# One product of 328 columns for gate, experts' way down and second-attention values; queries and keys of two tiles issued behind the routes

## The chip, the cores and the metric

The kernel runs on one core of one Trainium2 chip. The core has a matmul engine (PE, with its weight loads listed as PEld), a vector engine (DVE), an activation engine (ACT), a general engine (POOL) and a queue for transfers (SP). They run side by side and meet through semaphores. The metric is the device time of one execution in microseconds. The kernel before takes 1327.2 us, the median of three runs (1326.29 to 1328.05).

## The reference, cut to what matters

64 images become 4096 tokens of 192 values each. Two layers follow; the change lies in the second half of the first one: a layer norm, a router over eight small low-rank experts that add to the queries, keys and values, and an attention over each image's 64 tokens.

```python
qkv_base = x @ W_qkv.T + b_qkv                       # x: normalised tokens, 192 -> 576
logits = x_flat @ W_gate.T + b_gate                  # 192 -> 8
router_probs = jax.nn.softmax(logits, axis=-1)
top_k_weights, top_k_indices = jax.lax.top_k(router_probs, 2)
a_down = jnp.einsum('td,nrd->tnr', x_flat, A)        # the experts' way down, 192 -> 8*16
expert_out = jnp.einsum('tnr,nor->tno', a_down, B_lora) * scaling
...
sparse_out = jnp.einsum('tno,tn->to', expert_out, dispatch)
qkv = qkv_base + sparse_out                          # then softmax attention and a projection
```

## The kernel before, in words

The tokens are worked off in eight steps of 512 tokens, each step as four tiles of 128 tokens (t = 0 to 3). A step does the first attention, the stage that the change touches, the second attention, a third one with bands, the embedding of the next step's tokens, and that step's first norm and queries, keys and values. The first seven steps are a loop, the eighth stands written out. After the steps come 33 pairs of images through a small expert network.

The order on each engine is written by hand: each engine has its own program, and waits on counts of semaphores. Nothing is scheduled by a planner. PSUM, where PE writes, has eight banks of 512 columns.

All products with normalised tokens go through `products` (L409). It takes each operand as a high and a low part and sums five products, so a product of N columns is five matmuls of N columns. The weights loaded into the engine are the tokens (128 columns), and what streams past them is the weight matrix (N columns).

The stage between the two attentions runs like this:

- DVE adds the first attention's output to the tokens, normalises, and splits into high and low parts, tiles 0 and 1 first, then 2 and 3 (L1143 is the last instruction for a tile).
- PE turns a pair of tiles (L511, six transposes), ACT copies them back (L847), and PE does `route` for each of the two tiles: the gate (8 columns) and the experts' way down (128 columns) as one product of 136 columns. ACT copies the result out (L947).
- Behind the routes of tiles 0 and 1, PE does `base_qk` (queries and keys, 384 columns) of both tiles; behind the routes of tiles 2 and 3 it does `base_v` (values, 192 columns) of tiles 0, 1 and 2 and `base_qk` of tile 2.
- When all four routes have been copied, DVE works out the routes (L1315 to L1321), PE turns the weighted results (L587), and ACT copies them back (L953).
- While ACT copies, PE does `base_qk` and then `base_v` of tile 3. Then it adds the experts' way up on top of the same banks (L593 for queries and keys, L594 for values), tile by tile, and DVE adds the bias and hands the tiles to the second attention.

These are the lines of PE's program between the last route and the way up:

```python
pe.wait_ge(OUT[0].added, done[3])
base_v(0)
base_v(1)
base_qk(2)
pe.wait_ge(RT.copied, done[3])
base_v(2)
...                                  # four transposes (L587), each behind RT.down of its tile
base_qk(3)
pe.wait_ge(RT.turned_copied, done[3])
base_v(3)
```

Of the kernel before, what the change touches and what calls it, by code (L numbers as in the profile page):

```python
# [79 lines left out]
def build(nc, a):  # L80
    ctx = ExitStack()
    with ctx:
        def sb(name, shape, dt=F32):
            return ctx.enter_context(nc.sbuf_tensor(name, shape, dt))
# [4 lines left out]
        def sems(prefix, names):  # L89
# [5 lines left out]
        cst = sb("cst", [128, C_END])  # L95
        causal = sb("causal", [128, BANK], BF16)
        identb = sb("identb", [128, 128], BF16)
        qkv_w = [sb(f"qkv_w{i}", [128, 4, 3 * D], F32R) for i in range(3)]
        out_w = [sb(f"out_w{i}", [128, 2, D]) for i in range(3)]
        gate_w = sb("gate_w", [128, 4, GATE], F32R)  # L100
        qkv_b = sb("qkv_b", [128, 3 * D])
        lora_up = sb("lora_up", [128, 3 * D])
        anc_k = sb("anc_k", [128, NHG, AROWS])
# [132 lines left out]
        split_w = [(qkv_raw[1], qkv_w[1]), (gate_raw, gate_w), (qkv_raw[2], qkv_w[2]), (qkv_raw[0], qkv_w[0])] \  # L236
            + [(w1_raw[:, :, n:n + FF], w1[:, :, n:n + FF]) for n in range(0, EXPERTS * FF, FF)]


# [19 lines left out]
            return at_bank({0: (4, 5, 2, 3), 1: (0, 4, 2, 6), 2: (0, 2, 4, 6)}[LN.index(s)][t], 3 * TILE)  # L259

        def lora_bank(t, k, n):

            at = (t // 2 * 2 + k) * BANK
            return ps[t % 2][:, at:at + n]

# [133 lines left out]
        def _(pe):  # L399
            def bank(t, k, n=BANK):  # L400
                return ps[t % 2][:, k * BANK:k * BANK + n]

            def tok(t):
                return slice(t * TILE, (t + 1) * TILE)

            def products(dst, act_cols, w, w_cols, stop=True):

                for n, (x_c, w_c) in enumerate(TERMS):
                    mm = pe.matmul(dst, ln_t[:, x_c, act_cols], w[:, w_c, w_cols], start=(n == 0),  # L409
                                   stop=stop and n == len(TERMS) - 1)  # L410
                return mm
# [93 lines left out]
            def norm_stage(s, work, between=None):  # L505

                for p in (0, 2):
                    for t in (p, p + 1):
                        pe.wait_ge(s.split, done[t])
                        for c in range(3):  # L510
                            mm = pe.transpose(norm_bank(s, t)[:, c * TILE:(c + 1) * TILE],  # L511
                                              ln_s[:, t, :, :].rearrange("p s n -> p (s n)")[:, c * 128:(c + 1) * 128],
                                              ident)
                        mm.then_inc(s.turned, 1)
                    if between:
                        between(p)
# [39 lines left out]
            def step(i, last):  # L556
# [6 lines left out]
                def base_qk(t):  # L563
                    products(lora_bank(t, 0, 2 * D), tok(t), qkv_w[1], slice(0, 2 * D), stop=False)

                def base_v(t):
                    products(lora_bank(t, 1, D), tok(t), qkv_w[1], slice(2 * D, 3 * D), stop=False)

                def route(t):
                    if t >= 2:  # L570
                        pe.wait_ge(RT.copied, done[t - 2])
                    products(bank(t, 3, GATE), tok(t), gate_w, slice(0, GATE)).then_inc(RT.mm, 1)
                    if t == 1:
                        base_qk(0)
                        base_qk(1)

                norm_stage(LN[1], route)

                pe.wait_ge(OUT[0].added, done[3])
                base_v(0)  # L580
                base_v(1)
                base_qk(2)
                pe.wait_ge(RT.copied, done[3])
                base_v(2)
                for t in range(GROUP):
                    pe.wait_ge(RT.down, done[t])
                    mm = pe.transpose(ps[1][:, 3 * BANK + t * TILE:3 * BANK + (t + 1) * TILE], down[:, t, :], ident)  # L587
                mm.then_inc(RT.turned, GROUP)
                base_qk(3)
                pe.wait_ge(RT.turned_copied, done[3])  # L590
                base_v(3)
                for t in range(GROUP):
                    pe.matmul(lora_bank(t, 0, 2 * D), down_t[:, t, :], lora_up[:, 0:2 * D], start=False, stop=True)  # L593
                    pe.matmul(lora_bank(t, 1, D), down_t[:, t, :], lora_up[:, 2 * D:], start=False,  # L594
                              stop=True).then_inc(AT[1].qkv, 1)
                attention(AT[1], OUT[1], out_w[1], False, laid)

                norm_stage(LN[2], project_band_qkv)
# [231 lines left out]
        def _(act):  # L830
            def bank(t, k, n=BANK):
                return ps[t % 2][:, k * BANK:k * BANK + n]
# [107 lines left out]
            def step(i, last):  # L940
# [12 lines left out]
                act.activation(down_t.rearrange("p t n -> p (t n)"), ps[1][:, 3 * BANK:],  # L953
                               ACT.Copy).then_inc(RT.turned_copied, GROUP)
                attention(AT[1], OUT[1])
                def take_features(t):
# [722 lines left out]
```

## Time and profile before

| what | us |
|---|---|
| median of three runs | 1327.2 |
| the profiled execution's own time | 1327.15 |
| its span, first to last instruction | 1324.9 |
| PE busy with matmuls | 1084.6 (82%) |
| DVE busy | 751.1 (57%) |
| ACT busy | 528.6 (40%) |
| mean granted clock of PE | 0.874 |

The profile is of one execution. Busy time counts an engine's instructions; matmuls are pipelined, so a row of matmuls ends later than the next row starts. The granted clock is 1.00 at 2.4 GHz and 0.50 at 1.2 GHz; a value between the two in a stretch is a mean over both. The chain of waits goes back from the last instruction to what released it, step by step.

### The profile page before, as it was taken

Reading aid. Unit: us, or ns where it says so; the run is one execution under the profiler, and the core shown is the slowest. Engines: PE = TensorE matmul, PEld = TensorE weight load, DVE = VectorE, ACT = ScalarE, POOL = GpSimd, SP = SyncE. Lnnn points to the kernel's source line nnn. Section 1 sums busy time; section 2 is a strip of 40 time slices with the busy share of each in tenths; the row PEclk is TensorE's granted clock in tenths of the full one; section 3 lists DMA queues with packets and bytes.
Section 4 is the critical chain, followed back from the end, with each engine's and each line's share of the span. In section 5 each row is a group of like instructions: output and inputs, shape, how many; then the busy total and the mean of one; then the engine's idle time right before and its main releaser. Section 6 shows DMA issues by size and latency. Waiting matters only on the chain.

```text
span 1324.9 us, 33821 instructions
## 1 busy us (share of the span) xinstructions
PE 1084.6 (82%) x13133; PEld 932.0 (70%) x13134; DVE 751.1 (57%) x2187; ACT 528.6 (40%) x1137; POOL 168.6 (13%) x238
## 2 busy tenths in 40 slices
PE   2787988788879987898789877978798876499997
PEld 2566866686768765886578657956696666399996
DVE  4655565647563657366736664566446654366663
ACT  2645053506351435235532543254415450055552
POOL 1102010201010111001100101010101010023332
PEclk8899799969896989789978899799868995599999
DMA  9000020002000200020001000020002000011110
GB/s 365 13 13 1 3 73 13 1 2 73 7 6 3 72 1 13 2 71 3 13 2 51 23 13 2 14 60 13 2 2 68 13 2 3 24 40 43 42 42 23
DMA packets 34206, 40.80 MB, mean 31 GB/s; under 512 B 21088, under 2 KB 30720, under 8 KB 32672
## 3 DMA queue, kind: packets, MB, share of 16 engines
q1 hardware_dynamic: 31968, 35.62, 8.5%
q0 software_dynamic: 2112, 3.25, 1.1%
q8 instruction: 109, 1.79, 0.5%
q14 instruction: 17, 0.14, 0.0%
HBM read 26.12 MB, written 6.44 MB: 25 GB/s over the span
## 4 chain that ended last, share of the span: by engine, by line
PE 56%; DVE 21%; ACT 11%; issue 6%; POOL 3%; DMA 1%; SPq 1%; DVEq 0%; POOLq 0%; ACTq 0%
PE ps L409 9%; PE ps L681 6%; PE ps L541 5%; PE ps L816 5%; PE ps L788 4%; ACT arena L875 4%; PE ps L446 3%; PE ps L416 3%; DVE row_sum L1191 3%; POOL rstd L1046 2%; PE ps L456 2%; DVE arena L1201 2%; PE ps L641 2%; DVE stats L1119 2%; PE ps L672 2%
## 5 line engine op out<-in xcount | busy, mean ns | idle before, releaser
L409 PE MATMUL ps<-qkv_w,ln_t 128*128 128x384 f32 (+1 forms) x960 | 174.9, 342 | 16.1 <-ACT ln_t L847 14.9
L409 PEld LDWEIGHTS ps<-qkv_w,ln_t 128*128 128x128 f32 x960 | 163.4, 215 | 24.6 <-ACT ln_t L847 23.8
L1046 POOL TENSOR_TENSOR rstd<-var_eps,cst 128x2 f32<-128x2 f32 x64 | 44.1, 689 | 622.5 <-DVE var_eps L1127 622.5
L446 PE MATMUL ps<-arena 128*64 128x256 f32 x768 | 100.1, 396 | 24.0 <-ACT arena L875 13.5
L972 ACT ACTIVATE o_t<-ps 128x256 f32<-128x256 f32 (+1 forms) x32 | 9.6, 375 | 235.9 <-PE ps L690 235.9
L875 ACT ACTIVATE arena<-ps,cst 128x384 f32<-128x384 f32 x192 | 96.2, 605 | 0.0
L446 PEld LDWEIGHTS ps<-arena 128*64 128x64 f32 x768 | 51.8, 139 | 62.1 <-issue 26.2
L541 PE MATMUL ps<-tok_w,x_t 128*128 128x192 f32 x384 | 81.9, 380 | 14.0 <-DMA tok_b<-in_tok_b 9.0
L456 PE MATMUL ps<-cst,arena 128*128 128x128 f32 x384 | 57.3, 286 | 42.9 <-POOL arena L1053 21.6
L1053 POOL TENSOR_TENSOR arena<-arena,row_inv 128x768 f32<-128x768 f32 x32 | 47.1, 1472 | 343.8 <-DVE row_inv L1194 343.8
L1183 DVE TENSOR_REDUCE row_max<-ps 128x12 f32<-128x768 f32 x64 | 59.5, 930 | 53.4 <-PE ps L446 53.4
L541 PEld LDWEIGHTS ps<-tok_w,x_t 128*128 128x128 f32 x384 | 78.2, 229 | 15.5 <-DMA tok_b<-in_tok_b 8.6
L456 PEld LDWEIGHTS ps<-cst,arena 128*128 128x128 f32 x384 | 41.8, 143 | 58.8 <-DVE arena L1201 26.9
L681 PEld LDWEIGHTS ps<-vcat,arena 64*64 64x64 f32 x1536 | 79.9, 214 | 3.9 <-issue 3.1
L681 PE MATMUL ps<-vcat,arena 64*64 64x17 f32 x1536 | 81.7, 260 | 1.0 <-issue 1.0
L511 PE MATMUL ps<-cst,spare 128*128 128x128 f32 x288 | 45.9, 295 | 41.6 <-DVE spare L1143 41.5
L890 ACT ACTIVATE arena<-ps 128x768 f32<-128x768 f32 x64 | 51.9, 810 | 70.1 <-PE ps L456 70.1
L416 PE MATMUL ps<-cst,qk 128*128 128x128 f32 x480 | 71.1, 290 | 6.3 <-DVE states L1343 6.0
L816 PE MATMUL ps<-w,arena 128*128 x396 | 70.1, 327 | 0.9 <-DVE arena L1562 0.8
L511 PEld LDWEIGHTS ps<-cst,spare 128*128 128x128 f32 x288 | 35.0, 151 | 50.6 <-DVE spare L1143 31.0
L416 PEld LDWEIGHTS ps<-cst,qk 128*128 128x128 f32 x480 | 54.2, 146 | 23.0 <-issue 13.1
L788 PE MATMUL ps<-w,ln_t 128*128 x330 | 68.8, 355 | 1.4 <-ACT ln_t L1007 1.3
(217 smaller groups left out, 2128.6 us busy)
## 6 DMA issues: line engine op xcount, KB each, us to landing
x_t<-in_x SPq DMA_DIRECT2D x8, 1536.0 KB, 7.5
vals<-ln SPq DMA_DIRECT2D x64, 96.0 KB, 2.2
arena<-resid SPq DMA_DIRECT2D x66, 48.0 KB, 2.0
out_h<-arena POOLq DMA_DIRECT2D x66, 48.0 KB, 1.8
resid<-h SPq DMA_DIRECT2D x32, 96.0 KB, 1.6
arena<-in_w SPq DMA_DIRECT2D x1, 2304.0 KB, 13.4
arena<-in_qkv_w SPq DMA_DIRECT2D x3, 576.0 KB, 8.8
w<-in_w SPq DMA_DIRECT2D x1, 1728.0 KB, 10.8
```

What stands on the lines that cost most here:

```text
L409: mm = pe.matmul(dst, ln_t[:, x_c, act_cols], w[:, w_c, w_cols], start=(n == 0), stop=stop and n == len(TERMS) - 1)
L416: mm = pe.transpose(dst[:, c // NHG * BANK + c % NHG * TILE:][:, 0:TILE], qk[:, t, 4 * c:4 * c + 4, :].rearrange("p a b -> p (a b)"), ident)
L446: mm = pe.matmul(dst[64 * b:64 * b + 64, g * HG * SEQ:(g + 1) * HG * SEQ], q_t[:, t % 2, g, b * SEQ:(b + 1) * SEQ], k_blk[:, t % 2, b, g, ...
L456: mm = pe.transpose(dst[:, c * TILE:(c + 1) * TILE], prob[:, t, c * TILE:(c + 1) * TILE], ident)
L511: mm = pe.transpose(norm_bank(s, t)[:, c * TILE:(c + 1) * TILE], ln_s[:, t, :, :].rearrange("p s n -> p (s n)")[:, c * 128:(c + 1) * 128], ...
L541: mm = pe.matmul(tok_bank(t), x_t[:, k, tok(t)], tok_w[:, k, :], start=(k == 0), stop=(k == KIN - 1), skip_group_check=True)
L681: mm = pe.matmul(local_bank(t // 2)[n, at:at + VAUG], loc_t[n, t, h // HG, h % HG, :], vcat[n, t, 0, h, :], start=True, stop=True, skip_gr ...
L788: mm = pe.matmul(up_banks(u)[:, half, :], ln_t[:, x_c, u * TILE:(u + 1) * TILE], w1[:, w_c, bass.ds(e * FF + half * (FF // 2), FF // 2)], ...
L816: mm = pe.matmul(down_bank, hid_t[:, u, m, :], w2[:, bass.ds(e, 1), m, :].rearrange("p o n -> p (o n)"), start=(m == 0), stop=(m == MF - 1))
L875: op = act.activation(k_blk[:, t % 2, :, :, j * SEQ:(j + 1) * SEQ].rearrange("p b g n -> p g b n"), slot(t % 2, 2 * BANK)[:, BANK:BANK + N ...
L1046: pool.tensor_tensor(rstd[:, p:p + 2], var_eps[:, p:p + 2], half_neg.to_broadcast([128, 2]), ALU.pow).then_inc(s.rstd, 2)
L1183: dve.tensor_reduce(row_max[:, t, :], scores, AX.X, ALU.max).then_inc(s.max, 1)
```

## The change

Weights: the gate's and experts' 136 columns are laid behind the 576 columns of the second attention's weight matrix, so that values (192) and routes (136) are 328 neighbouring columns. `route` is now one product of these 328 columns, and `base_v` is gone. The matrix keeps its amount of memory and is filled by the same transfers; two instructions of the set-up on ACT and two on DVE write it in two pieces per row.

PSUM banks: queries and keys of tiles 0 to 3 go to banks 0, 4, 2 and 6, values and routes to banks 3, 7, 1 and 5. The weighted results are turned into bank 6, where tile 3's queries and keys go later.

Order on PE: only tile 0's queries and keys stand behind the first two routes; those of tiles 1 and 2 stand behind the last two. Tile 3's queries and keys now wait until ACT has copied the turned results out of their bank. The waits of the routes of tiles 2 and 3 on ACT's copies (`RT.copied`) are gone; each pair of routes waits on `OUT[0].added`.

PE's rows in one step before, from the transposes of tiles 0 and 1 to the way up of tile 0 (`gate_w` and `qkv_w` are the two weight matrices, `ln_t` the turned tokens, `spare` what DVE made for turning; the size is that of the output):

```order
L511 MATMUL ps<-cst,spare 128x128 x6
L409 MATMUL ps<-gate_w,ln_t 128x136 x10
L409 MATMUL ps<-qkv_w,ln_t 128x384 x10
L511 MATMUL ps<-cst,spare 128x128 x6
L409 MATMUL ps<-gate_w,ln_t 128x136 x10
L409 MATMUL ps<-qkv_w,ln_t 128x192 x10
L409 MATMUL ps<-qkv_w,ln_t 128x384 x5
L409 MATMUL ps<-qkv_w,ln_t 128x192 x5
L587 MATMUL ps<-cst,spare 128x128 x4
L409 MATMUL ps<-qkv_w,ln_t 128x384 x5
L409 MATMUL ps<-qkv_w,ln_t 128x192 x5
L593 MATMUL ps<-lora_up,spare 128x384
```

and the same stretch of PE now (lines have moved by a few):

```order
L515 MATMUL ps<-cst,spare 128x128 x6
L413 MATMUL ps<-qkv_w,ln_t 128x328 x10
L413 MATMUL ps<-qkv_w,ln_t 128x384 x5
L515 MATMUL ps<-cst,spare 128x128 x6
L413 MATMUL ps<-qkv_w,ln_t 128x328 x10
L413 MATMUL ps<-qkv_w,ln_t 128x384 x10
L583 MATMUL ps<-cst,spare 128x128 x4
L413 MATMUL ps<-qkv_w,ln_t 128x384 x5
L588 MATMUL ps<-lora_up,spare 128x384
```

Ten matmuls of 384 columns stood ahead of the second six transposes, now five do; 25 matmuls stood between the last routes and the four transposes of the weighted results, now ten.

PE's rows with their waits around those four transposes, before:

```order
L409 MATMUL ps<-qkv_w,ln_t 128x384 x5
L409 MATMUL ps<-qkv_w,ln_t 128x192 [waits route_copied]
L409 MATMUL ps<-qkv_w,ln_t 128x192 x4
L587 MATMUL ps<-cst,spare 128x128 [waits route_down] x4
L409 MATMUL ps<-qkv_w,ln_t 128x384 x5
L409 MATMUL ps<-qkv_w,ln_t 128x192 [waits route_turned_copied]
```

and now:

```order
L413 MATMUL ps<-qkv_w,ln_t 128x328 x4
L413 MATMUL ps<-qkv_w,ln_t 128x384 x10
L583 MATMUL ps<-cst,spare 128x128 [waits route_down] x4
L413 MATMUL ps<-qkv_w,ln_t 128x384 [waits route_turned_copied]
L413 MATMUL ps<-qkv_w,ln_t 128x384 x4
```

The wait on ACT's copy stood ahead of the last five matmuls of ten, now it stands ahead of all five that are left. The rows of DVE, ACT, POOL and SP stand in the same order as before.

```diff
-        qkv_w = [sb(f"qkv_w{i}", [128, 4, 3 * D], F32R) for i in range(3)]
+        qkv_w = [sb(f"qkv_w{i}", [128, 4, 3 * D + (GATE if i == 1 else 0)], F32R) for i in range(3)]
-        gate_w = sb("gate_w", [128, 4, GATE], F32R)
+        gate_w = qkv_w[1][:, :, 3 * D:]
...
         def lora_bank(t, k, n):
-
-            at = (t // 2 * 2 + k) * BANK
-            return ps[t % 2][:, at:at + n]
+            return at_bank(((0, 3), (4, 7), (2, 1), (6, 5))[t][k], n)
+
+        def route_bank(t):
+            return lora_bank(t, 1, D + GATE)[:, D:]
+
+        turned_down_bank = at_bank(6, GT)
...
-                def base_v(t):
-                    products(lora_bank(t, 1, D), tok(t), qkv_w[1], slice(2 * D, 3 * D), stop=False)
-
                 def route(t):
-                    if t >= 2:
-                        pe.wait_ge(RT.copied, done[t - 2])
-                    products(bank(t, 3, GATE), tok(t), gate_w, slice(0, GATE)).then_inc(RT.mm, 1)
+
+                    products(lora_bank(t, 1, D + GATE), tok(t), qkv_w[1], slice(2 * D, 3 * D + GATE)).then_inc(RT.mm, 1)
                     if t == 1:
                         base_qk(0)
+                    if t == 3:
                         base_qk(1)
-
-                norm_stage(LN[1], route)
-
-                pe.wait_ge(OUT[0].added, done[3])
-                base_v(0)
-                base_v(1)
-                base_qk(2)
-                pe.wait_ge(RT.copied, done[3])
-                base_v(2)
+                        base_qk(2)
+
+                norm_stage(LN[1], route, lambda p: pe.wait_ge(OUT[0].added, done[p + 1]))
+
                 for t in range(GROUP):
                     pe.wait_ge(RT.down, done[t])
-                    mm = pe.transpose(ps[1][:, 3 * BANK + t * TILE:3 * BANK + (t + 1) * TILE], down[:, t, :], ident)
+                    mm = pe.transpose(turned_down_bank[:, t * TILE:(t + 1) * TILE], down[:, t, :], ident)
                 mm.then_inc(RT.turned, GROUP)
+                pe.wait_ge(RT.turned_copied, done[3])
                 base_qk(3)
-                pe.wait_ge(RT.turned_copied, done[3])
-                base_v(3)
...
-                    act.activation(gates[:, t, :], bank(t, 3, GATE), ACT.Copy).then_inc(RT.copied, 1)
+                    act.activation(gates[:, t, :], route_bank(t), ACT.Copy).then_inc(RT.copied, 1)
```

## Rows read from the trace of the kernel before

**Rows 1.** The page's chain that ended last, by engine.
```profile
PE 56%; DVE 21%; ACT 11%; issue 6%; POOL 3%; DMA 1%; SPq 1%; DVEq 0%; POOLq 0%; ACTq 0%
```

**Rows 2.** Stretches of the stage: us, busy per engine (instructions), clock, DMA.
```profile
477.60:500.50 22.90, 19.70 (x93) 16.84 (x92) 11.14 (x45) 5.60 (x14) 0.98 (x2) 0.78 0.00 1
616.30:636.40 20.10, 16.71 (x93) 14.10 (x92) 11.12 (x45) 5.50 (x14) 1.03 (x2) 0.92 0.00 1
```

**Rows 3.** The same view from one such stage to the next.
```profile
90.10:203.20 113.10, 94.79 (x1421) 78.83 (x1420) 67.95 (x176) 48.91 (x110) 12.80 (x15) 0.89 0.09 26
...
910.30:1029.00 118.70, 100.62 (x1421) 84.10 (x1420) 67.89 (x175) 48.91 (x110) 12.77 (x15) 0.84 0.08 23
```

**Rows 4.** PE in order of time, step of 616 us: start, duration, instructions, idle before.
```profile
619.13 1.49 PE L409 MATMUL ps<-gate_w,ln_t 128*128 128x136 f32 x10
620.42 3.40 PE L409 MATMUL ps<-qkv_w,ln_t 128*128 128x384 f32 x10
623.66 0.82 PE L511 MATMUL ps<-cst,spare 128*128 128x128 f32 x6
624.73 1.33 PE L409 MATMUL ps<-gate_w,ln_t 128*128 128x136 f32 x10 [0.25 <-ACT ln_t L847]
625.90 2.75 PE L409 MATMUL ps<-qkv_w,ln_t 128*128 128x192 f32 x20
630.08 1.00 PE L587 MATMUL ps<-cst,spare 128*128 128x128 f32 x4 [1.43 <-DVE spare L1321]
630.84 1.79 PE L409 MATMUL ps<-qkv_w,ln_t 128*128 128x384 f32 x10
632.47 0.83 PE L593 MATMUL ps<-lora_up,spare 128*128 128x384 f32 x2
...
633.46 0.81 PE L593 MATMUL ps<-lora_up,spare 128*128 128x384 f32 x2
```

**Rows 5.** PE in order of time, step of 478 us.
```profile
480.38 2.40 PE L409 MATMUL ps<-gate_w,ln_t 128*128 128x136 f32 x10
482.58 3.50 PE L409 MATMUL ps<-qkv_w,ln_t 128*128 128x384 f32 x10
485.88 1.39 PE L511 MATMUL ps<-cst,spare 128*128 128x128 f32 x6
487.30 1.34 PE L409 MATMUL ps<-gate_w,ln_t 128*128 128x136 f32 x10
...
492.66 1.00 PE L587 MATMUL ps<-cst,spare 128*128 128x128 f32 x4 [1.45 <-DVE spare L1321]
...
495.79 1.53 PE L593 MATMUL ps<-lora_up,spare 128*128 128x384 f32 x2
...
499.47 0.81 PE L593 MATMUL ps<-lora_up,spare 128*128 128x384 f32 x2
```

**Rows 6.** Granted clock (third value from the end) in stretches of both steps.
```profile
620.00:621.00 1.00, 1.00 (x7) 1.00 (x6) 0.07 (x1) 0.00 (x0) 0.69 (x1) 0.58 0.07 16
623.00:624.00 1.00, 1.00 (x7) 0.96 (x7) 0.00 (x0) 0.00 (x0) 0.00 (x0) 0.71 0.00 0
```

**Rows 7.** The same view, step of 478 us.
```profile
486.00:487.00 1.00, 1.00 (x7) 0.96 (x5) 0.00 (x0) 0.24 (x1) 0.00 (x0) 0.50 0.00 0
...
493.00:494.00 1.00, 1.00 (x6) 0.82 (x6) 0.21 (x2) 0.25 (x1) 0.00 (x0) 0.94 0.00 0
...
497.00:498.00 1.00, 1.00 (x5) 0.75 (x4) 0.27 (x1) 0.00 (x0) 0.00 (x0) 0.86 0.00 0
```

**Rows 8.** PE in order of time, first norm of a next step, at clock 1.00.
```profile
580.54 3.11 PE L409 MATMUL ps<-qkv_w,ln_t 128*128 128x384 f32 x20 [0.25 <-ACT ln_t L847]
583.48 0.82 PE L511 MATMUL ps<-cst,spare 128*128 128x128 f32 x6
```

**Rows 9.** DVE's last split of tiles 2 and 3, step of 616 us.
```profile
621.79 0.86 DVE L1143 TENSOR_TENSOR spare<-ln,spare 128x64 fp32r<-128x64 f32 x4
```

**Rows 10.** ACT's copy of the turned results, step of 478 us.
```profile
493.75 0.60 ACT L953 ACTIVATE spare<-ps 128x512 f32<-128x512 f32 x1 [3.18 <-PE ps L587]
```

More of the change, by code:

```diff
@@ L234, in build @@
         rot_b = spare[:, 720:912].rearrange("p (u s f) -> p u s f", s=2, f=4)
-        split_w = [(qkv_raw[1], qkv_w[1]), (gate_raw, gate_w), (qkv_raw[2], qkv_w[2]), (qkv_raw[0], qkv_w[0])] \
+        split_w = [(qkv_raw[1], qkv_w[1][:, :, 0:3 * D]), (gate_raw, gate_w), (qkv_raw[2], qkv_w[2]), (qkv_raw[0], qkv_w[0])] \
             + [(w1_raw[:, :, n:n + FF], w1[:, :, n:n + FF]) for n in range(0, EXPERTS * FF, FF)]
@@ L564, in base_qk @@
                     products(lora_bank(t, 0, 2 * D), tok(t), qkv_w[1], slice(0, 2 * D), stop=False)
-                def base_v(t):
-                    products(lora_bank(t, 1, D), tok(t), qkv_w[1], slice(2 * D, 3 * D), stop=False)
                 def route(t):
-                    if t >= 2:
-                        pe.wait_ge(RT.copied, done[t - 2])
-                    products(bank(t, 3, GATE), tok(t), gate_w, slice(0, GATE)).then_inc(RT.mm, 1)
+                    products(lora_bank(t, 1, D + GATE), tok(t), qkv_w[1], slice(2 * D, 3 * D + GATE)).then_inc(RT.mm, 1)
                     if t == 1:
                         base_qk(0)
+                    if t == 3:
                         base_qk(1)
-                norm_stage(LN[1], route)
-                pe.wait_ge(OUT[0].added, done[3])
-                base_v(0)
-                base_v(1)
-                base_qk(2)
-                pe.wait_ge(RT.copied, done[3])
-                base_v(2)
+                        base_qk(2)
+                norm_stage(LN[1], route, lambda p: pe.wait_ge(OUT[0].added, done[p + 1]))
                 for t in range(GROUP):
                     pe.wait_ge(RT.down, done[t])
-                    mm = pe.transpose(ps[1][:, 3 * BANK + t * TILE:3 * BANK + (t + 1) * TILE], down[:, t, :], ident)
+                    mm = pe.transpose(turned_down_bank[:, t * TILE:(t + 1) * TILE], down[:, t, :], ident)
                 mm.then_inc(RT.turned, GROUP)
+                pe.wait_ge(RT.turned_copied, done[3])
                 base_qk(3)
-                pe.wait_ge(RT.turned_copied, done[3])
-                base_v(3)
                 for t in range(GROUP):
                     pe.matmul(lora_bank(t, 0, 2 * D), down_t[:, t, :], lora_up[:, 0:2 * D], start=False, stop=True)
-                    pe.matmul(lora_bank(t, 1, D), down_t[:, t, :], lora_up[:, 2 * D:], start=False,
-                              stop=True).then_inc(AT[1].qkv, 1)
+                    pe.matmul(lora_bank(t, 1, D), down_t[:, t, :], lora_up[:, 2 * D:], start=False, stop=True,
+                              skip_group_check=True).then_inc(AT[1].qkv, 1)
                 attention(AT[1], OUT[1], out_w[1], False, laid)
@@ L952, in step @@
                 act.wait_ge(RT.turned, done[3])
-                act.activation(down_t.rearrange("p t n -> p (t n)"), ps[1][:, 3 * BANK:],
+                act.activation(down_t.rearrange("p t n -> p (t n)"), turned_down_bank,
                                ACT.Copy).then_inc(RT.turned_copied, GROUP)
```

## The prediction

> **What bounds the kernel now.** I read the chain of waits first: 56% of the span is PE, 21% DVE, 11% ACT [rows 1]. So PE's work counts where it stands on the chain, and DVE's where PE waits for it. Then I laid the view of stretches over the stage that the change touches, from the end of the first attention's projection to the end of the way up. The eight steps fall into two kinds: four take 20.1 us at a mean clock of 0.92 (those near 70, 203, 616 and 1029 us), four take 22.9 us at 0.78 (338, 478, 751 and 887 us); one of each is shown [rows 2]. I call them A and B. Their instructions are the same, so the 2.8 us between them are the clock. Last I read both kinds in order of time [rows 4, 5].
>
> In a step of kind A, PE does the ten route products of tiles 0 and 1 at 619.13, ten products of 384 columns from 620.42, transposes from 623.66, the other routes from 624.73, 20 products from 625.90, and is then idle for 1.43 us until DVE has worked out the routes (630.08). The way up starts at 632.47 [rows 4]. The clock was 0.50 once: a mean of 0.58 in 620 to 621 and of 0.71 in 623 to 624 [rows 6] puts that between 620.16 and 623.58. In kind B the clock is 0.50 until about 487.0, so over the first routes too, and again from 493.88 to 497.28, behind the idle time of 1.45 us, over the last products and the start of the way up [rows 5, 7].
>
> So there are two levers: the time from the first routes to the last (DVE's chain hangs on it), and what stands between DVE's chain and the end of the way up.
>
> **Prices of a product.** At full clock ten products of 136 columns take 1.17 to 1.18 us to the next row (624.73 to 625.90; before that 1.29) [rows 4]: 0.118 each. Twenty products, half 384 and half 192 columns, take 583.48 - 580.54 = 2.94 us [rows 8]. The 15 of 192 and 5 of 384 of kind A fit 192 columns at the same 0.118 as 136, so 384 cost 0.294 - 0.118 = 0.176. At 0.50, ten of 136 take 2.20 (0.22 each) and ten of 384 take 3.30 (0.33 each) [rows 5]. No row shows 328. Its bounds are the neighbours: 0.118 and 0.176 at full clock, 0.22 and 0.33 at half. It is nearest to 384, and in proportion to columns I take 0.15 and 0.28.
>
> So a pair (136 and 192) at 0.236 becomes 0.15, and at half clock 0.44 becomes 0.28. Twenty pairs a step are 1.7 to 3.2 us of PE work less, 14 to 26 us in eight steps. Most of it isn't on the chain: the values stood in time in which PE would have waited for DVE anyway.
>
> The Trainium skill (TensorE: Matmul & The Clock Gate, "Back-to-back issue gap") gives 81 ns a matmul for 128 columns and 131 ns for 512 in a sustained stream. Read between these, a pair would cost some 170 ns and 328 columns 107, an estimate from that page: 20 pairs would save 1.3 us a step instead of 1.7. The rows here are dearer (118 and 176), and they decide.
>
> **Kind A now, step by step.** Ten products of 328: six at 0.15 to the clock's fall, four at 0.28, to 621.15. One lot of five 384 at 0.33, not two: to 622.8. DVE's split of the second pair ends at 622.65 [rows 9], so it no longer waits for PE and just doesn't hold it up. Transposes start 0.86 us earlier. At half clock the first product follows 1.42 us behind (485.88 to 487.30 [rows 5]) and not 1.07: 0.5 earlier. Ten of 328 take 1.5 instead of 1.17: the routes end 0.2 earlier. If the early fall of the clock doesn't come, because the same stretch is now a denser stream, it is five of 384 done by 621.5, transposes when the split lands, and the routes 1.0 earlier. I take 0.6, the middle.
>
> DVE's chain moves with it: the four transposes start at 629.5. Behind the routes PE has ten products, 1.76 us, instead of 20. It ends them at about 627.3 and is idle for 2.2 us, not 1.43. Then comes the new wait: ACT's copy starts 0.1 behind the last transpose and takes 0.60 [rows 10], and PE has nothing for that time: it waits a second time, some 0.8 us. Before, the five of 384 columns covered it. Queued behind that wait are tile 3's queries and keys, the way up and the whole second attention; DVE's bias and ACT wait for these.
>
> The clock decides what follows. In kind B it fell behind 1.45 us of idle time, in kind A 1.43 us did not bring it down. With 2.2 and 0.8 us I take it to fall in all eight steps, at the place of kind B: 1.22 us behind the start of the transposes (492.66 to 493.88), for 3.4 us. In A that is 630.7 to 634.1. The last five products start at 631.23 (ACT's copy ends 0.6 earlier than the 631.78 that follow from 631.08 + 0.10 + 0.60) and take 5 x 0.33 = 1.65, to 632.9: +0.4 against 632.47. The way up takes 0.97 a tile at full clock (632.47 to 633.46 and on [rows 4]); at half clock, 1.2 us of it lose 0.6. A gets 1.0 us longer. Bounds: -0.8 if the clock holds and the early fall is gone; +2.7 if the low stretch lasts twice as long (6.8 us), which costs the way up 2.3.
>
> **Kind B now.** Ten of 328 at 0.28 end at 483.18. In A the clock came back behind ten products of 384 without a gap; in B the thinner gate products didn't bring it back. I take it to come back 3.4 us earlier now, at 483.6: five of 384 end at 484.37, transposes start then, the first product follows 1.07 later, at 485.44 instead of 487.30. Less 0.33 for the wider products, the routes end 1.4 to 1.5 earlier; I take 1.4. The copy of the turned results ends at 492.95, not 494.35; the last five products take 493.0 to 493.9, still at full clock; the way up starts 1.9 earlier than 495.79. It then stands wholly in the low stretch and loses 1.7 us there, where before it lost 0.77 (495.79 to 499.47 for three tiles, 3.68 instead of 2.91 [rows 5]). B gets 1.0 us shorter. Bounds: -2.7 if the clock holds behind the chain; -0.1 if the early stretch stays as long as it is.
>
> **What costs nothing.** The waits on `OUT[0].added` ask for what DVE did before its split. Dropped waits on ACT's copies were met: PE waited for ACT's other copy (L847) there [rows 4]. The two longer writes of the set-up are done once. The way up and all behind it are the same instructions on other banks.
>
> **The sum.** 4 x 1.0 - 4 x 1.0 = 0. The profiled execution took 1327.15 us (its span 1324.9 and 2.25 around it), and the median of the runs is 1327.2, so the forecast is 1327.2. The bounds are 4 x (-0.8) + 4 x (-2.7) = -14 and 4 x 2.7 - 4 x 0.1 = +10.4. One more spread lies outside the stage: the seven stretches from one stage to the next hold the same work and took 113.1 to 118.7 us, at a clock of 0.89 and 0.84 [rows 3]. The stage now ends at other moments, and which steps are of which kind can change; two steps that change over are some 5 us to either side. The forecast's own range is 1321 to 1333.
>
> **Rivals.**
> *The low clock behind the routes lasts (slower).* PE has half as much to do beside DVE's chain and a second wait behind it. If the clock comes back only 6.8 us after its fall, A pays 2.7 and B's gain is gone: 1327.2 + 10.4 = 1337.6, and 1332 if half the steps do. For it: in B the clock did stay low for 6.8 us over a thin stream. Against it: the products of 384 and the way up are dense. It decides once the third tile's way up still runs at half clock.
> *The clock holds (faster).* Then the earlier routes and the shorter PE work reach the end: 1327.2 - 14 = 1313, or 1320 for half of it. For it: 1.43 us of idle time were harmless in A. Against it: 1.45 were not in B, and now it is 2.2 and 0.8.
> *The steps' rest decides (either side).* Three steps whose rest goes from long to short or back, 3 x 2.8 = 8 us (half of 118.7 - 113.1 each): 1319 or 1335.
> *The change doesn't save PE work.* If 328 columns cost as much as the two products did, the last ten routes end 0.9 later than I have them (10 x 0.086) in each step, less 0.2 that overlap: some 5 us, 1332.
>
> **Chances.** A measurement here can tell 0.2% (2.7 us) from no change. Forecast 0.42, of which 0.26 within 0.2%, 0.09 faster, 0.07 slower. The low clock lasts 0.17, slower. The clock holds 0.20, faster. The rest decides 0.17: 0.10 faster, 0.07 slower. No saving 0.04, slower. Together: faster 0.39, same 0.26, slower 0.35. The range is 1314 to 1337.
>
> **What would show it.** Products of 328 columns at 0.15 (full) and 0.28 us (half); transposes of the second pair 0.9 to 1.9 us earlier behind the first; PE idle for some 2.2 us ahead of the four transposes and 0.8 ahead of tile 3's products; the clock at 0.50 there in all eight steps; the stage at about 21 to 22 us in all of them instead of 20.1 and 22.9. Wrong would be a stage under 20 us in most steps (the clock holds), one over 23 (it stays low), or a difference that lies outside the stage.

## The result and the profile after

The changed kernel takes 1338.36 us in the median of six runs (1336.47 to 1341.16), the kernel before 1328.55 (six runs): a ratio of 1.0071, interval 1.0051 to 1.0092. It is 0.7% slower where no change was forecast, 1.4 us above the end of the range. The profiled execution took 1339.09 us; its span is 1337.4. A profile is of one execution, and those of the runs with 40 and with 24 waits below are of executions some 9 and 12 us slower than the medians, so of them only the places of PE's pauses are read.

First the stage itself. The view of stretches of the changed kernel (us, busy per engine with its instructions, clock, DMA), the stage in three of the eight steps and the sum over all eight, which answers to [rows 2]:

```profile
209.73:230.85 21.12, 15.65 (x73) 12.20 (x72) 11.14 (x45) 5.56 (x14) 1.00 (x2) 0.92 0.00 1
350.29:373.32 23.03, 17.87 (x73) 14.43 (x72) 11.14 (x45) 5.50 (x14) 0.99 (x2) 0.78 0.00 1
632.46:653.68 21.22, 15.75 (x73) 12.22 (x72) 11.14 (x45) 5.56 (x14) 1.00 (x2) 0.92 0.00 1
...
sum 170.84, PE 127.41 PEld 99.69 DVE 89.10 ACT 44.40 POOL 7.97; mean PE 15.93 PEld 12.46 DVE 11.14 ACT 5.55 POOL 1.00
```

Seven steps take 20.9 to 21.2 us and one 23.0. The same view of the kernel before sums to 172.0:

```profile
sum 172.01, PE 145.56 PEld 123.62 DVE 89.15 ACT 44.45 POOL 8.02; mean PE 18.20 PEld 15.45 DVE 11.14 ACT 5.56 POOL 1.00
```

So the eight stages together got 1.2 us shorter. PE in order of time in the step of 632 us, which answers to [rows 4]:

```profile
635.35 2.62 PE L413 MATMUL ps<-qkv_w,ln_t 128*128 128x328 f32 x15 [0.24 <-ACT ln_t L842]
638.40 0.99 PE L515 MATMUL ps<-cst,spare 128*128 128x128 f32 x6 [0.43 <-DVE spare L1138]
639.62 3.50 PE L413 MATMUL ps<-qkv_w,ln_t 128*128 128x328 f32 x20 [0.23 <-ACT ln_t L842]
645.37 0.99 PE L583 MATMUL ps<-cst,spare 128*128 128x128 f32 x4 [2.26 <-DVE spare L1316]
647.12 1.65 PE L413 MATMUL ps<-qkv_w,ln_t 128*128 128x384 f32 x5 [0.75 <-ACT spare L948]
648.57 1.48 PE L588 MATMUL ps<-lora_up,spare 128*128 128x384 f32 x2
```

The two forecast idle times are there, 2.26 and 0.75 us. The first row holds ten products of 328 columns and five of 384, the third ten and ten: five of 384 cost 3.50 - 2.62 = 0.88 us, 0.176 each. Behind the routes the granted clock falls (the same view of stretches, 1 us each; the clock is the third value from the end):

```profile
646.00:647.00 1.00, 0.37 (x2) 0.14 (x1) 0.00 (x0) 0.53 (x1) 0.00 (x0) 1.00 0.00 0
647.00:648.00 1.00, 0.88 (x4) 0.89 (x5) 0.00 (x0) 0.06 (x1) 0.00 (x0) 0.76 0.00 0
648.00:649.00 1.00, 1.00 (x4) 0.90 (x3) 0.00 (x0) 0.00 (x0) 0.00 (x0) 0.50 0.00 0
...
651.00:652.00 1.00, 1.00 (x5) 0.71 (x4) 0.67 (x3) 0.00 (x0) 0.00 (x0) 1.00 0.00 0
```

The loss lies behind the stage. Stretches from the stage's end to the next step's stage, as in [rows 3], the rests of the steps, of the changed kernel:

```profile
91.06:209.73 118.67, 94.76 (x1421) 78.79 (x1420) 67.80 (x175) 49.03 (x110) 12.80 (x15) 0.88 0.09 25
...
653.68:772.79 119.11, 95.09 (x1421) 78.79 (x1420) 67.80 (x175) 48.91 (x110) 12.80 (x15) 0.89 0.09 25
...
933.86:1046.42 112.56, 94.57 (x1421) 77.83 (x1420) 67.77 (x175) 49.07 (x110) 12.80 (x15) 0.91 0.09 25
sum 826.39, PE 667.36 PEld 550.94 DVE 474.62 ACT 343.15 POOL 89.63; mean PE 95.34 PEld 78.71 DVE 67.80 ACT 49.02 POOL 12.80
```

and their sum in the kernel before:

```profile
sum 807.09, PE 676.34 PEld 565.70 DVE 475.30 ACT 341.93 POOL 89.60; mean PE 96.62 PEld 80.81 DVE 67.90 ACT 48.85 POOL 12.80
```

That is 19.3 us more, though PE is busy for 9.0 us less: it is idle 28.3 us longer. Behind the last stage 5.7 us come back (270.1 instead of 275.8; why, isn't shown), so -1.2 + 19.3 - 5.7 is, but for 0.1, the 12.5 us between the spans. Where PE idles, the view of waits says (line, what it waited for, us in total, times, longest). Kernel before, the waits for "issue", that is for nothing that the profile shows:

```profile
PE ps L446 <- issue: 10.5, 8, 1.3
PE ps L641 <- issue: 9.8, 8, 1.4
PE ps L541 <- issue: 5.1, 7, 1.0
PE ps L672 <- issue: 1.3, 1, 1.3
PE ps L681 <- issue: 1.0, 1, 1.0
```

Changed kernel (its L450 is L446 of before, its L446 is L442, its L676 is L681):

```profile
PE ps L446 <- issue: 32.8, 6, 6.3
PE ps L450 <- issue: 10.4, 8, 1.3
PE ps L676 <- issue: 6.4, 8, 1.2
```

The 10.4 us of the score products stay. The pauses in the third attention (L641) and the embedding (L541) have gone, and a new one of 4.3 to 6.3 us stands at each of the six returns to the loop's head, ahead of the first product of a pass. Together PE's pauses for "issue" grew from 27.7 to 49.6 us. One of the new ones:

```profile
607.79 0.80 PE L446 MATMUL ps<-causal,identb 128*128 128x512 bf16 x2 [5.75 <-issue]
```

In the kernel before this product follows without a gap:

```profile
591.90 0.87 PE L416 MATMUL ps<-cst,qk 128*128 128x128 f32 x6
592.61 0.60 PE L442 MATMUL ps<-causal,identb 128*128 128x512 bf16 x2
```

The last stretch, which leads out of the loop, has no such wait, and is the short one, 112.6 us.

The change takes 20 matmuls and their 20 weight loads out of a pass of PE's loop, so that a pass is 40 rows shorter and everything behind the stage stands 40 rows earlier. The Trainium skill (Runtime: NRT & Kernel Launch, "Instruction fetch mechanics") says that instructions come in blocks of 256, fetched one after the other, and that a taken branch to a block not held makes the engine wait. The rows agree as far as they go: the wait stands at the branch, and nothing else is waited for. But by this rule a loop of nearly 3000 rows would wait wherever it stands, and in the runs below it doesn't; it carries a hint on its branch back (`hint_back_edge`), which no run left out.

### The profile page after: what moved, and what is told of

Read it like the earlier page. It is cut to its first block, busy times and chain, and to the rows that moved or that the text cites. A ratio compares the mean times of both kernels' runs of the same rounds, so it can differ in the third digit from the quotient of the medians.

```text
span 1337.4 us, 33501 instructions
## 1 busy us (share of the span) xinstructions
PE 1055.5 (79%) x12973; PEld 892.1 (67%) x12974; DVE 750.2 (56%) x2187; ACT 529.9 (40%) x1137; POOL 168.6 (13%) x238
## 4 chain that ended last, share of the span: by engine, by line
PE 49%; DVE 26%; ACT 11%; issue 8%; POOL 3%; DMA 1%; SPq 1%; DVEq 0%; POOLq 0%; ACTq 0%
PE ps L413 7%; PE ps L676 5%; PE ps L811 5%; PE ps L783 4%; PE ps L450 4%; ACT arena L870 4%; PE ps L420 3%; POOL rstd L1041 3%; DVE row_sum L1186 2%; DVE stats L1114 2%; PE ps L460 2%; DVE arena L1196 2%; PE ps L588 2%; PE ps L667 2%; ACT arena L879 2%
## 5 line engine op out<-in xcount | busy, mean ns | idle before, releaser
L413 PE MATMUL ps<-qkv_w,ln_t 128*128 128x384 f32 (+2 forms) x960 | 174.2, 339 | 25.3 <-ACT ln_t L842 17.7
L413 PEld LDWEIGHTS ps<-qkv_w,ln_t 128*128 128x128 f32 x960 | 159.8, 206 | 37.9 <-ACT ln_t L842 23.1
L450 PE MATMUL ps<-arena 128*64 128x256 f32 x768 | 106.6, 416 | 24.0 <-ACT arena L870 13.5
L450 PEld LDWEIGHTS ps<-arena 128*64 128x64 f32 x768 | 54.1, 146 | 66.9 <-issue 32.3
L545 PE MATMUL ps<-tok_w,x_t 128*128 128x192 f32 x384 | 76.4, 367 | 9.0 <-DMA tok_b<-in_tok_b 9.0
L864 ACT ACTIVATE arena<-ps 128x384 f32<-128x384 f32 x64 | 31.8, 496 | 122.9 <-PE ps L420 121.5
L545 PEld LDWEIGHTS ps<-tok_w,x_t 128*128 128x128 f32 x384 | 74.1, 220 | 9.1 <-DMA tok_b<-in_tok_b 8.6
L676 PE MATMUL ps<-vcat,arena 64*64 64x17 f32 x1536 | 71.4, 242 | 6.4 <-issue 6.4
L676 PEld LDWEIGHTS ps<-vcat,arena 64*64 64x64 f32 x1536 | 69.3, 187 | 9.3 <-issue 8.8
L515 PEld LDWEIGHTS ps<-cst,spare 128*128 128x128 f32 x288 | 31.3, 143 | 58.6 <-DVE spare L1138 38.0
## 6 DMA issues: line engine op xcount, KB each, us to landing
w<-in_w SPq DMA_DIRECT2D x1, 1728.0 KB, 10.8
```

The source lines that it names most:

```text
L450: mm = pe.matmul(dst[64 * b:64 * b + 64, g * HG * SEQ:(g + 1) * HG * SEQ], q_t[:, t % 2, g, b * SEQ:(b + 1) * SEQ], k_blk[:, t % 2, b, g, ...
L545: mm = pe.matmul(tok_bank(t), x_t[:, k, tok(t)], tok_w[:, k, :], start=(k == 0), stop=(k == KIN - 1), skip_group_check=True)
L676: mm = pe.matmul(local_bank(t // 2)[n, at:at + VAUG], loc_t[n, t, h // HG, h % HG, :], vcat[n, t, 0, h, :], start=True, stop=True, skip_gr ...
```

## The experiments

**Is it the place of the code?** The loop has a parameter for the place ("slot") of PE's first instruction in a block of 256:

```diff
-            with nc.Fori(0, STEPS - 1, engines=bass.OrderedEngineSet([pe.engine]), hint_back_edge=True) as i:
+            with nc.Fori(0, STEPS - 1, engines=bass.OrderedEngineSet([pe.engine]), hint_back_edge=True,
+                         head_slot={pe.engine: 128}) as i:
```

The changed kernel with 128:

> The changed kernel with one option more on PE's loop over the steps: its first instruction is loaded at slot 128 of a block of 256 instructions. All work, waits and the order stay. Theory A (code): PE idles 4.3 to 6.3 us at six of the loop's ends because the instructions of the loop's head are not at hand, and that hangs on where the loop stands in memory. Then the idle time ahead of the first scores falls under 0.5 us at all six, the stretch from one stage to the next falls from some 94.7 us to the 88.3 that the one end without a stall shows, and the time is 1300 to 1315 us. Theory B (data): PE waits there for something that the change moved (banks, ACT's or DVE's copies of tile 0). Then the idle time stays at 4 to 6 us and the time at 1336 to 1341 us. Theory C (clock): the low clock behind the loop's end is what costs. Then the idle time goes or stays, but the time stays within 5 us of 1338.

1347.46 us, ratio 1.0134 (1.0098 to 1.0171), outside all three expectations. The wait at the loop's end is gone, and the kernel is slower still. Its pauses now stand in the third attention (L636 is L641 of before, L667 its L672):

```profile
PE ps L636 <- issue: 15.2, 15, 1.7
PE ps L667 <- issue: 10.9, 8, 1.5
PE ps L450 <- issue: 10.5, 8, 1.3
```

and the clock is lower there, 0.84 to 0.88 in a step's rest against 0.87 to 0.91:

```profile
229.71:348.72 119.01, 99.89 (x1419) 84.10 (x1420) 67.92 (x176) 49.14 (x110) 12.80 (x15) 0.84 0.09 25
```

So the wait goes with the code's place, but taking it away does not bring the time back. The changed kernel as it was, with 40 pairs of waits per pass that are long met, one instruction a pair, to give the loop its old length:

```diff
+                for _ in range(40):
+                    pe.wait_ge(LN[1].split, done[3])
+                    pe.wait_ge(LN[1].copied, done[3])
                 for t in range(GROUP):
                     pe.wait_ge(RT.down, done[t])
```

> The changed kernel with 40 more instructions on PE in each step, waits on semaphores that are already met, ahead of the four transposes of the weighted results, where PE is idle for 2.26 us: the loop gets as long again as before the change. Theory A (code): the loop's end stands where it stood before, the idle time at the loop's ends falls under 0.5 us, and the time is 1300 to 1318 us (the waits themselves may cost up to 1 us a step). Theory B (data): the idle time at the loop's ends stays at 4 to 6 us, and the time is 1336 to 1350 us.

1336.76 us, 1.0036 (0.999 to 1.0082). There is no wait at the loop's end, as theory A has it, and PE pauses where the kernel before does (10.9 us in the third attention, 5.1 in the embedding). But the time is not theory A's: the interval holds both no change and the 0.71% of the change as it came. So this run doesn't show how much of the 0.7% the wait is. The kernel before with slot 0 and with slot 128:

> The kernel before with PE's loop at slot 0 of a block, nothing else: its body is 12 blocks and some 10 instructions long, so the branch back then stands some ten instructions behind a block's start, as I take it to do in the changed kernel. Theory A (code): PE now idles 4 to 6 us at each of the six or seven loop ends here too, and the time is 1345 to 1365 us. Theory B (data): nothing changes, 1326 to 1332 us and no idle time there.

> The kernel before with PE's loop at slot 128 of a block, a control for the option itself: the branch back then stands in the middle of a block. Theory A (code): no idle time at the loop's ends, 1324 to 1332 us. Theory B (data): the same.

1321.29 us (0.9935, 0.991 to 0.9959) and 1303.05 us (0.9795, 0.9742 to 0.9847), both faster than either theory had them. At slot 0 the unchanged computation has the wait at the loop's end, six times:

```profile
PE ps L442 <- issue: 30.2, 6, 5.9
PE ps L446 <- issue: 10.5, 8, 1.3
PE ps L681 <- issue: 6.2, 8, 1.1
```

That settles that the wait comes with the code's place; why it stands at some slots and not at others, no row shows. That this kernel is still faster than as it came lies in its stages: they sum to 155.4 us instead of 172.0, five of them at a clock of 1.00.

**Or the moment at which it starts?** One memset more on DVE ahead of the first embedding, loop at 128 (`dve.memset(spare[:, 0:1536], 0.0)`), in both kernels:

> The changed kernel with the loop at slot 128 (1347.5 us) and one 1536-element memset on DVE ahead of the first embedding, so that all eight steps start some 1 us later against whatever runs free on the chip. Theory 'the clock decides, and a fall behind the two waits in every step ties each step to it': the later start is lost within a step or two, steps stay at 139 to 140 us, the time is 1340 to 1352. Rival 'it is chance where the low stretches fall': the time moves by more than 10 us, to 1335 or less, as the kernel before does for small edits.

> The kernel before with the loop at slot 128 (1303.1 us) and the same memset, so the same later start. Theory 'the kernel before is not tied to the clock in every step': its time moves with the start, by 5 to 30 us from 1303, and its steps stay of several lengths (133 to 140 us). Rival 'slot 128 itself makes the kernel before faster, by the fetch of its code': the time stays at 1300 to 1307.

1345.40 us (1.0154, 1.0108 to 1.02) and 1303.38 us (0.9828, 0.9778 to 0.9878), as without it (1347.46 and 1303.05). My theory that the kernel before would move with its start fell. The shift was small: the first stage began 0.9 us later in the kernel before and 1.6 us in the changed one.

**What do the idle times behind the routes cost?** The changed kernel, loop at 128, with products that fill both:

```diff
+                for _ in range(3):
+                    pe.matmul(at_bank(6, 2 * D), ident, lora_up[:, 0:2 * D], start=True, stop=True)
                 for t in range(GROUP):
                     pe.wait_ge(RT.down, done[t])
...
                 mm.then_inc(RT.turned, GROUP)
+                for _ in range(3):
+                    pe.matmul(lora_bank(0, 0, D), ident, qk[:, 0, 0:HEADS, HD:32], start=False, stop=False)
                 pe.wait_ge(RT.turned_copied, done[3])
```

> The changed kernel with its loop's first PE instruction at slot 128 of a code block (as in the run before it of that placement, 1347.5 us), and six products added per step that fill PE's two idle times behind the routes: three of 384 columns ahead of the wait for DVE's weighted results (some 0.53 us), three of 192 columns of zeros behind the four transposes (some 0.35 us). The added products change no value. Theory 'the clock decides': what the change costs comes from the low clock behind the two waits, after which every step runs through the same low stretches and takes 139 to 140 us. With PE busy in both, the clock holds through the way up at 1.00, the stage is 18.8 to 19.5 us, the steps are no longer all 139 to 140, and the time is 1300 to 1325. Rival 'the waits themselves, or the order behind them, decide': filling an idle time with work that nothing needs brings nothing; the stage is 21 to 22 us and the time 1340 to 1355.

1302.98 us (0.9816, 0.977 to 0.9861): 44 us faster than without, by work that nothing needs. But the 24 instructions also move what is behind them. The control has, in both places, 12 pairs of waits that are long met, again one instruction a pair:

```diff
+                for _ in range(12):
+                    pe.wait_ge(LN[1].split, done[3])
+                    pe.wait_ge(LN[1].copied, done[3])
```

> The changed kernel with the loop at slot 128 (1347.5 us) and, in the two places where the run with the added products has them, 12 waits each that are long met: the code behind them stands in the same slots as in that run (1303.0 us), but PE gets no work. Theory 'the clock decides, and PE's idle times behind the routes let it fall': idle times of 2.3 and 0.75 us stay, the clock falls there, the stage is 21 us, steps take 139 to 140 us, and the time is 1338 to 1352. Rival 'the added products helped by moving the code behind them': 1298 to 1310.

1325.17 us (0.9958, 0.9927 to 0.9989): neither theory. In both runs PE pauses ahead of the same products, the 521st and the 1032nd behind the stage, so the code stands alike. Half of the 44 us is the code's place (1347 to 1325), half the filled idle time (1325 to 1303). The stage without added instructions, then with the products, in one step each, both at slot 128:

```profile
208.84:229.71 20.87, 15.43 (x73) 12.07 (x72) 11.14 (x45) 5.56 (x14) 0.98 (x2) 0.92 0.00 0
```

```profile
610.00:629.57 19.57, 16.79 (x85) 12.98 (x84) 11.13 (x45) 5.56 (x14) 1.00 (x2) 1.00 0.00 0
```

With the products the clock stays at 1.00 through five stages and falls in three only early, over the first routes (0.92). The eight stages sum to 158.9 us; without added instructions, at this and other slots, they sum to 168.5 to 174.4. So the products shorten the stages by some 10 to 15 us, and where the rest of the 22 lies isn't shown. To see which of the two idle times matters, tile 2's queries and keys go behind the four transposes (no instruction added, none moved behind them):

```diff
                     if t == 3:
                         base_qk(1)
-                        base_qk(2)
...
                 mm.then_inc(RT.turned, GROUP)
+                base_qk(2)
                 pe.wait_ge(RT.turned_copied, done[3])
```

> The changed kernel with the loop at slot 128 (1347.5 us), and tile 2's queries and keys moved from in front of the four transposes to behind them, so that they fill the second idle time (0.75 us) and leave the first one 0.9 us longer (3.1 us). Same instructions, same slots behind them. Theory 'the clock decides': if the first idle time brings it down, which is the longer one, nothing is won: stage 20.5 to 22 us, 1338 to 1352. If the second wait is what matters (the rows behind the transposes at half clock), the clock holds as in the run with the added products, and the time is 1303 to 1320. Rival 'the waits cost their own length': the second idle time is gone, 0.8 us in each of 8 steps, 1341.

1345.33 us (1.0095, 1.0063 to 1.0126). The second idle time is gone and the first is longer, 3.13 us:

```profile
642.95 1.00 PE L582 MATMUL ps<-cst,spare 128*128 128x128 f32 x4 [3.13 <-DVE spare L1317]
```

The stages sum to 171.0 us: nothing is won, so a first idle time of this length is enough by itself. And in the kernel before (loop at 128) the second wait alone, one line moved:

```diff
+                pe.wait_ge(RT.turned_copied, done[3])
                 base_qk(3)
-                pe.wait_ge(RT.turned_copied, done[3])
                 base_v(3)
```

> The kernel before with the loop at slot 128 (1303.1 us) and one line moved: PE waits for ACT's copy of the turned results ahead of tile 3's queries and keys instead of behind them, as the changed kernel must. This is the second wait alone, without the product of 328 columns and without the move of queries and keys behind the routes. By itself it costs some 0.7 us a step (ACT's 0.6 us copy no longer has work beside it), 5 us in all: 1308. Theory 'the clock decides': with this idle time added to the 1.4 us ahead of it, the clock falls there in nearly all steps, the stage is 21 to 23 us in all of them, most steps take 139 to 140 us, and the time is 1325 to 1345. Rival 'the product of 328 columns or the move decides': 1305 to 1312.

1320.18 us (0.9942, 0.9914 to 0.997), between the two expectations: 17 us more than 1303, where the wait itself is 0.75 us a step, 6 in all. The stages are 7.8 us longer (171.3 against 163.6), the rests 6.0, with the clock at 0.88 in six of seven of them (two of seven without the wait).

**Before and after at equal places.** The changed kernel at slot 0, where a third pair was to show that the change costs everywhere:

> The changed kernel with the loop at slot 0; the kernel before took 1321.3 us there, 1303.1 at slot 128 and 1327 to 1331 as it came. A third pair at the same slot. Theory 'the change costs by itself, through the clock, wherever the code stands': slower than 1321 here too, by 10 to 40 us, 1331 to 1360, with steps of 139 us and more. Rival 'only the placement makes the difference between before and after': within 8 us of 1321.

1296.99 us (0.9757, 0.9709 to 0.9804), the fastest of all: that theory fell too, and so did its rival. Its stages are no better than at other slots (174.3 us), but PE has hardly a pause beside the fixed one, and the rest of a step takes 110 to 113 us:

```profile
PE ps L450 <- issue: 11.8, 9, 1.4
PE ps L446 <- issue: 1.5, 7, 0.2
PE ps L676 <- issue: 1.4, 4, 0.4
```

```profile
91.76:201.79 110.03, 92.47 (x1419) 77.21 (x1420) 67.78 (x176) 48.97 (x110) 12.81 (x15) 0.92 0.09 27
...
sum 778.30, PE 650.63 PEld 540.59 DVE 474.51 ACT 342.12 POOL 89.62; mean PE 92.95 PEld 77.23 DVE 67.79 ACT 48.87 POOL 12.80
```

The stage of the kernel before is 40 rows longer. So its loop must start 40 slots earlier for the code behind the stage to stand alike. Three such pairs:

> The kernel before with its loop at slot 216. Its stage has 40 rows more than the changed one, so everything behind the stage stands in the slots in which the changed kernel has it with its loop at slot 0 (1297.0 us, where PE has no pause over 0.4 us in the third attention, and 85.8 to 88.6 us from the second attention's end to the next step's mark). Theory 'the slots of the code behind the stage decide': the pauses in the third attention (0.5 to 1.4 us in the kernel before elsewhere) are gone, that stretch takes 85 to 89 us, and the time is 1290 to 1308. Rival 'it was the change that gained there': that stretch stays at 89 to 94 us and the time at 1315 to 1330.

> The changed kernel with its loop at slot 168, so that the code behind the stage stands where the kernel before has it at slot 128 (1303.1 us). Theory 'the slots of the code behind the stage decide': one pause of about 0.6 us in the third attention's first half and one of 1.3 us later, 88 to 92 us behind the second attention, 1298 to 1315, not the 1347.5 of slot 128. Rival 'the change costs by itself': 1320 to 1350.

> The changed kernel with its loop at slot 40, so that the code behind the stage stands where the kernel before has it at slot 0 (1321.3 us, with PE idle for 4 to 6 us at the loop's end in six of seven steps). Theory 'the slots decide': the same idle time at the loop's end, 92 to 95 us behind the second attention, and 1310 to 1330. Rivals: without the idle time at the loop's end, since the loop's first slot is another one, 1295 to 1310; 'the change costs by itself', 1335 and more.

| slots, before / after | before | after | ratios to before as it came | stages, sum | rests, sum |
|---|---|---|---|---|---|
| 216 / 0 | 1299.80 | 1296.99 | 0.9791 (0.9716 to 0.9865) / 0.9757 (0.9709 to 0.9804) | 163.7 / 174.3 | 792.8 / 778.3 |
| 128 / 168 | 1303.05 | 1311.89 | 0.9795 (0.9742 to 0.9847) / 0.9878 (0.9808 to 0.9949) | 163.6 / 169.9 | 798.5 / 793.9 |
| 0 / 40 | 1321.29 | 1336.30 | 0.9935 (0.991 to 0.9959) / 1.0064 (1.0031 to 1.0096) | 155.4 / 174.4 | 821.5 / 820.2 |

Behind the stage, each pair pauses at the same lines. Here the changed kernel at slot 168, whose L667 and L636 are L672 and L641 of before:

```profile
PE ps L450 <- issue: 10.4, 8, 1.3
PE ps L667 <- issue: 9.2, 8, 1.4
PE ps L636 <- issue: 5.6, 8, 1.2
```

and the kernel before at slot 128:

```profile
PE ps L446 <- issue: 10.4, 8, 1.3
PE ps L672 <- issue: 10.1, 8, 1.6
PE ps L641 <- issue: 5.3, 8, 0.8
```

The match goes down to the instruction. Counted in matmuls from the end of the stage, these two pause ahead of the 513th and the 1024th in every pass of the loop; the changed kernel at slot 128 does so ahead of the 533rd and the 1044th (and of a third between them): 40 slots are 20 matmuls with their 20 weight loads. So these pauses belong to places in the code.

With the code behind the stage at equal places, the changed kernel takes between 2.8 us less and 15.0 more; the run with 40 waits above, a fourth such pair, gave +0.36% (-0.1% to +0.82%). Only the 15.0 lies clear of the intervals, and there the changed kernel came out as the rival had it, at 1336 and not at 1310 to 1330. Nor is all of this the change's own, since the loop's head stands at different slots within a pair: the kernel before at slot 216 pauses in the first attention behind three of its six returns to the head, where the changed kernel at slot 0 doesn't:

```profile
PE ps L416 <- issue: 3.8, 3, 2.0
```

At one and the same slot of the loop it would have looked like -24 us (slot 0) or +44 us (slot 128). The products that fill the idle times, with the loop at 232 for the best place behind them:

> The changed kernel with the six added products in PE's two idle times (they change no value) and its loop at slot 232, so that the code behind them stands where the changed kernel has it with its loop at slot 0 (1297.0 us). Both gains together, if each is what it is taken for: the stage at 19.5 to 20.5 us instead of 21 to 22.8 (8 times some 1.7), and 85 to 89 us behind the second attention without pauses: 1275 to 1292. If the two are one and the same gain: 1293 to 1305. If the products' gain was chance: 1297 and above.

1314.82 us (0.9876, 0.981 to 0.9942), where "the products' gain was chance" had it. Yet the stages are as hoped (19.6 to 20.5 us), and the third attention has hardly a pause. But a new pause of 0.7 to 2.7 us stands in the first attention behind every loop end, so the two gains don't simply add:

```profile
725.40 0.65 PE L450 MATMUL ps<-arena 128*64 128x256 f32 x4 [2.71 <-issue]
```

## Why the prediction was wrong

*Price of the product: right.* Its 0.15 us at full clock follow from the first row of PE above (2.62 - 0.88 = 1.74 for ten, less some 0.2 by which the last outlasts the next start).

*Idle times and clock behind the routes: right for this run.* 2.2 and 0.8 us were forecast, 2.26 and 0.75 came; the clock falls there in every step of the profile, and with the idle times filled it falls there in none. But they are not enough by themselves: at slot 168, with the same idle times, it held in three of eight steps, each of which had been at half clock over the first routes. One of them, from the four transposes to behind the way up:

```profile
219.00:227.00 8.00, 7.18 (x36) 5.42 (x37) 4.15 (x12) 0.88 (x2) 0.00 (x0) 1.00 0.01 2
```

*The stage: right in its sum, by 1.2 us, and partly by luck.* "About 21 to 22 us" became 20.9 to 21.2 in seven steps. Kind A got 0.8 to 1.1 us longer (1.0 forecast), three steps of kind B 1.7 shorter (1.0 forecast), one stayed at 23.0. But the low clock over the first routes, which the forecast counts by half in A and for 3.4 us in B, is gone in seven steps: each has one low stretch of 3.4 us, behind the idle times. The step of 23.0 us has both, the later one for 6.8 us, as in the rival "the low clock lasts". The working also slips twice. A's routes "1.0 earlier" leaves out the 0.33 us of wider products. In B the fall of the clock is left at 493.88 although the transposes were moved 1.4 us earlier; by A's rule B gets 1.3 us shorter. Neither moves the forecast by more than 1.3 us.

*What failed is "What costs nothing", in its last sentence: "The way up and all behind it are the same instructions on other banks."* They are, but 40 rows earlier in PE's program. In the rows that is a wait of 32.8 us at six returns to the loop's head, against 10.8 us of other pauses that went (9.8 + 5.1 + 1.3 + 1.0 became 6.4); the rests grew by 19.3 us. In the two profiles the sign of the result is this term, which had the value nothing. That the place of the code makes such waits, and moves the time of one computation by more than 0.7%, is shown by the slots. That the 0.7% itself comes from it is not: with the old place restored the kernel took 1.0036 (0.999 to 1.0082). The prediction had named "a difference that lies outside the stage" as a sign of being wrong, and that came. The rival "the steps' rest decides" had the place and 1335 us, but as a change of kinds by the clock; and with three steps at 2.8 us, where six of the seven rests grew by 2.1 to 5.6 us (118.67 against 113.08 in the first).

*The chain had a row for it.* It put 6% of the span down to "issue" [rows 1], some 80 us in which an engine waited for nothing shown; how much of this is code, no row tells. I took prices for PE, DVE and ACT from that line and none for this.

*Kinds A and B were no property of the steps.* By slots alone, the stages of the kernel before sum to 155.4, 163.6, 163.7 or 172.0 us; the changed one's are 168 to 174 where nothing was added to it. So the kernel before as it came had the dearest stage of its four, which flattered the change: in the three pairs the eight stages are 6 to 19 us dearer after it. The rests give back 1 to 15 us.

*Still open:* why pauses of 1 to 3 us in the third attention go with up to 8 us more in a step's rest. The rows show lower clock along with it (0.84 against 0.92), and only the slots differ; how one leads to the other wasn't separated. That the pauses are the fetch of code fits how they move with the slot, but no row names it.

The best version found is the changed kernel at slot 0, 2.4% under the kernel before as it came; the kernel before at slot 216 can't be told apart from it.

## What to carry to other kernels

An edit that adds or removes instructions in a long hand-written loop also moves all code behind it: compare before and after with that code at equal places, or try a few places of each, before crediting the edit with a per cent. Read the waits for "issue" by line as one reads those for engines. An idle time ahead of a dense stretch can cost more than its length when the clock falls behind it: 6 us of waits cost 17 here, and products that nothing needs, in idle time, paid 22.

## What the runs showed of the hardware

- The first slot of a loop moved one and the same computation from 1303 to 1321 us (kernel before, 128 and 0) and from 1297 to 1347 (changed kernel, 0 and 128).
- Ahead of the first product behind the loop's branch, PE waited 4 to 6 us each of the six times it was taken in three programs (the changed kernel as it came and at slot 40, the kernel before at slot 0), and at most 0.2 us in the others. In two of these others, PE paused for 0.4 to 2.7 us a little further on.
- PE's pauses inside a pass stood ahead of the same products in every pass, and 40 slots moved them by 20 matmuls and their 20 weight loads (513th to 533rd, 1024th to 1044th).
- One memset more at the start, which put the first stage 0.9 and 1.6 us later, moved neither kernel's median by more than 2.1 us.
